# Scores in sixteen 32x32 tiles, values in shared banks, and layer 2's x loaded transposed

### What does this kernel compute?

```python
qkv = (x @ Wqkv + bqkv).reshape(b, n, 3, h, dh)
q, k, v = ...
mask = adj + eye(n) > 0
scores = einsum('bhnd,bhmd->bhnm', q, k) * scale
scores = where(mask, scores, finfo.min)
attn = softmax(scores)
y = einsum('bhnm,bhmd->bhnd', attn, v)
...
x = layernorm(x + (y @ Wproj + bproj))     # layer 1, then the same for layer 2
```

### Which lines change?

Four things change together. (1) K is kept once (`k_t`), and a score product takes 32 rows: sixteen tiles of 32x32, each streaming 64 columns, with the four row groups writing to four PSUM banks; the mask addition reads the first half of each bank. (2) Values are written into the first halves of V's and the projection's banks, now one tensor `ps_vz`; the values wait for the residual addition of the pair before instead of the eviction of `ps_y`. (3) In layer 1, VectorE transposes the 32x32 blocks of each output into `z_t`, which is also stored, to `hidden_t`; layer 2 loads its x from there in four DMAs a pair, already transposed. TensorE's transposes and the identity go. The rows of Wqkv and Wproj, and x_t, are permuted on the host to match. (4) V of the last slots is no longer computed a slot ahead.

```diff
 def scores(par, p):
-    w = HL * NODES
     for g in range(KT):
         for rt in range(RT):                                # RT: 2 -> 4
-            rows, c0 = slice(ROWS * rt, ROWS * rt + ROWS), rt * E + g * w
+            rows = slice(DH * rt, DH * rt + DH)
             for b in range(2):
                 m0 = p * P + b * NODES
                 for nh in range(HALVES):
                     r, n0 = Q * (HALVES * b + nh), m0 + nh * Q
-                    last = nc.tensor.matmul(
-                        ps_s[r:r + Q, c0:c0 + w].rearrange("p (h m) -> p h m", h=HL),
-                        q_t[par][rows, g, n0:n0 + Q], k_x[par][rows, g, :, m0:m0 + NODES],
-                        start=True, stop=True)
+                    last = nc.tensor.matmul(s_of(rt, g)[r:r + Q, :],
+                                            q_t[par][rows, g, n0:n0 + Q], k_t[par][rows, g, m0:m0 + NODES],
+                                            start=True, stop=True)
...
+def s_of(rt, g):
+    return ps_s[:, rt, g * NODES:(g + 1) * NODES]           # ps_s: [P, RT, E], four banks
+def y_of():
+    return ps_vz[:, :, 0:E // 2].rearrange("p b (g n) -> p b g n", g=KT)
...
 # TensorE, slot
-    if not v_ahead(s, 0):
-        values(s, 0)
-    next_x(s)
+    values(s)
...
-    pe.wait_ge(yl_kept, s.count(0) + YL_CREDIT)
+    pe.wait_ge(z_ready, s.count(0) + Z_CREDIT)
...
-    last = nc.tensor.matmul(ps_y[DH * hh:DH * hh + DH, b, g * NODES:(g + 1) * NODES],
+    last = nc.tensor.matmul(y_of()[DH * hh:DH * hh + DH, b, g, :],
...
-    if s.has(1) and v_ahead(s, 1):
-        values(s, 1)
...
-    pe.wait_ge(z_ready, s.count(0) + Z_CREDIT)
-    if s.has(AHEAD) and s.pair(AHEAD)[0] > 0:
-        pe.wait_ge(xt_kept, s.count(AHEAD + 1))
-    dense(ps_zt[:],
+    dense(ps_vz[:, 1, :],
...
 # ScalarE
-    if t < KT:
-        for hl in range(HL):
-            last = nc.scalar.activation(k_x[par][:, t, hl, :], ps_qk[t % 2][:], ACT.Identity,
-                                        scale=half[:, hl:hl + 1], bias=b_kx[:, layer, hl, t:t + 1])
-    else:
-        last = nc.scalar.activation(q_t[par][:, t - KT, :], ps_qk[t % 2][:], ACT.Identity, ...)
+    kept = k_t[par][:, t, :] if t < KT else q_t[par][:, t - KT, :]
+    bias = b_qk[:, layer, (t + KT) % TILES:(t + KT) % TILES + 1]
+    last = nc.scalar.activation(kept, ps_qk[t % 2][:], ACT.Identity, bias=bias)
...
-    if s.pair(AHEAD)[0] > 0:
-        act.wait_ge(t_done, s.count(AHEAD + 1 - PAIRS))
-        keep_xh(par, p, ps_zt)
-    else:
-        act.wait_ge(v_done, s.count(1))
-        act.wait_ge(x_loaded[s.k % 4], s.ring(AHEAD, 4))
-        keep_xh(par, p, x_in[s.k % 4])
+    act.wait_ge(v_done, s.count(1))
+    act.wait_ge(x_loaded[s.k % 4], s.x_ring(AHEAD))
+    keep_xh(par, p, x_in[s.k % 4])
...
 # VectorE, end of a slot
+    if s.has(-1) and s.pair(-1)[0] + 1 < LAYERS:
+        dve.wait_ge(out_ready, s.count(0) + Z_CREDIT)
+        dve.wait_ge(t_stored, s.count(-1, LOADED))
+        nc.vector.transpose(z_t[:], z_out[1 - b][:]).then_inc(zt_ready, 1)
...
 # the DMA queue
+    for c in range(P // Q):                                 # layer 2's x
+        blocks = hidden_t[bass.ds(row, P), c * P:(c + 1) * P].rearrange("(q r) f -> r q f", q=P // Q)
+        sp.dma_start(x_in[b][c * Q:(c + 1) * Q, :].rearrange("r (q f) -> r q f", q=P // Q), blocks
+                     ).then_inc(x_loaded[b], LOADED)
...
+    if s.has(-2) and s.pair(-2)[0] + 1 < LAYERS:
+        sp.wait_ge(zt_ready, s.count(-1))
+        sp.sem_inc(passed, 1)
+        sp.dma_start(hidden_t[bass.ds(s.pair(-2)[1], P), :], z_t[:]).then_inc(t_stored, LOADED)
```

More of the change, by code:

```diff
@@ L48 @@
 HALVES = NODES // Q
-RT = 2
-ROWS = P // RT
-HL = HG // RT
+RT = P // DH
 STAGES = 3
@@ L70, with gnn_kernel @@
 LOADED = 16
-def gnn_kernel(nc, x, x_t, adj, ident, eye, weights, out):
+def gnn_kernel(nc, x, x_t, adj, eye, weights, out):
     ctx = ExitStack()
@@ L87, in gnn_kernel @@
         sources = [x, hidden]
-        t_sources = [x_t, hidden]
+        hidden_t = nc.dram_tensor("hidden_t", [PAIRS * P, E], FP32, kind="Internal").ap()
         targets = [hidden, out]
@@ L101, in gnn_kernel @@
         b_p = sb("b_p", [P, LAYERS, E])
-        idn = sb("idn", [P, P])
         adj_i = sb("adj_i", [P, NODES], INT32)
@@ L111, in gnn_kernel @@
         q_t = [sb(f"q_t{b}", [P, KT, TOK]) for b in range(2)]
-        k_x = [sb(f"k_x{b}", [P, KT, HL, TOK]) for b in range(2)]
-        half = sb("half", [P, HL])
-        b_kx = sb("b_kx", [P, LAYERS, HL, KT])
+        k_t = [sb(f"k_t{b}", [P, KT, TOK]) for b in range(2)]
         v_s = [sb(f"v_s{b}", [P, E]) for b in range(2)]
@@ L121, in gnn_kernel @@
         x_res = [sb(f"x_res{b}", [P, E]) for b in range(2)]
+        z_t = sb("z_t", [P, E])
         z_out = [sb(f"z_out{b}", [P, E]) for b in range(2)]
@@ L130, in gnn_kernel @@
         rstd = sb("rstd", [P, 1])
-        ps_s = pb("ps_s", [P, H * NODES])
+        ps_s = pb("ps_s", [P, RT, E])
         ps_qk = [pb(f"ps_qk{b}", [P, TOK]) for b in range(2)]
[L134 to L138, removed]
+        ps_vz = pb("ps_vz", [P, 2, E])
         const_in = sem("const_in")
@@ L144, in gnn_kernel @@
         res_loaded = [sem(f"res_loaded{b}") for b in range(2)]
+        zt_ready = sem("zt_ready")
+        t_stored = sem("t_stored")
         stored = [sem(f"stored{b}") for b in range(2)]
-        half_set = sem("half_set")
-        kx_bias = sem("kx_bias")
         mask_step = sem("mask_step")
@@ L155, in gnn_kernel @@
         v_done = sem("v_done")
-        t_done = sem("t_done")
         s_done = sem("s_done")
@@ L201, in place @@
         def place(g, hh):
-            return (hh // HL) * (H // RT) + g * HL + hh % HL
+            return hh * KT + g
         class Slot:
@@ L221, in ring, with x_ring @@
                 return self.j * (UNROLL // size * LOADED) + LOADED * c
+            def x_ring(self, plus):
+                layer, _ = self.pair(plus)
+                c = (layer * PAIRS + self.k + plus) // X_RING + 1
+                each = LOADED * (1 if layer == 0 else P // Q)
+                base = 0 if layer == 0 else LOADED * PAIRS // X_RING
+                if not self.fixed or layer == self.layer:
+                    return self.j * (UNROLL // X_RING * each) + base + each * (c - layer * PAIRS // X_RING)
+                return base + each * ((UNROLL * self.j + self.layer * PAIRS + self.k + plus - layer * PAIRS) // X_RING + 1)
             def tiles(self, t):
@@ L258, in run_slots @@
                     between(layer + 1)
-        def y_of(ps):
-            return ps[:, :, 0:E // 2].rearrange("p b (g n) -> p b g n", g=KT)
+        def s_of(rt, g):
+            return ps_s[:, rt, g * NODES:(g + 1) * NODES]
+        def y_of():
+            return ps_vz[:, :, 0:E // 2].rearrange("p b (g n) -> p b g n", g=KT)
         def by_graph(y):
             return y[:].rearrange("p (g b n) -> p b g n", g=KT, b=2)
-        def v_ahead(s, plus):
-            return not s.has(GROUP + plus)
         block = ctx.enter_context(nc.Block())
@@ L282, in load_x @@
             def load_x(layer, row, b):
-                sp.dma_start(x_in[b][:], t_sources[layer][bass.ds(row, P), :]).then_inc(x_loaded[b], LOADED)
+                if layer == 0:
+                    sp.dma_start(x_in[b][:], x_t[bass.ds(row, P), :]).then_inc(x_loaded[b], LOADED)
+                    return
+                for c in range(P // Q):
+                    blocks = hidden_t[bass.ds(row, P), c * P:(c + 1) * P].rearrange("(q r) f -> r q f", q=P // Q)
+                    sp.dma_start(x_in[b][c * Q:(c + 1) * Q, :].rearrange("r (q f) -> r q f", q=P // Q), blocks
+                                 ).then_inc(x_loaded[b], LOADED)
             def load_w(layer, piece):
@@ L316, in _ @@
             sp.dma_start(x_res[0][:], sources[0][0:P, :]).then_inc(res_loaded[0], LOADED)
-            sp.dma_start(idn[:], ident).then_inc(ident_in, LOADED)
             sp.wait_ge(wq_low, 1)
@@ L386, in slot @@
                     if layer > 0:
-                        sp.wait_ge(stored[s.k % 2], s.ring(LOAD - PAIRS, 2, 1))
+                        sp.wait_ge(t_stored, s.count(LOAD - PAIRS + 1, LOADED))
                         sp.sem_inc(passed, 1)
@@ L405, in dense @@
                 return last
[L407 to L410, removed]
             def qk_tile(t, par, count):
@@ L477, in next_scores, with values @@
                     scores(((s.k + 2) // GROUP) % 2, (s.k + 2) % GROUP)
-            def values(s, plus):
-                par, p = ((s.k + plus) // GROUP) % 2, (s.k + plus) % GROUP
+            def values(s):
+                par, p = (s.k // GROUP) % 2, s.p
                 tok = slice(p * P, p * P + P)
-                pe.wait_ge(v_kept, s.count(plus) + V_CREDIT)
-                dense(ps_v[:],
+                pe.wait_ge(v_kept, s.count(0) + V_CREDIT)
+                dense(ps_vz[:, 0, :],
                       lambda r: xt_h[par][:, r, tok], lambda r: xt_l[par][:, r, tok],
```

(54 more changed lines are left out.)

### Where does the old version spend its time?

The page is one execution under the profiler, slowest core; times in us unless marked ns, Lnnn a source line. Parts: engine busy times, 40 slices in busy tenths (PEclk is TensorE's granted clock), DMA queues, the critical chain, the costliest instruction groups (busy, mean ns, idle before and its releaser), DMA issues. The chain is left out here.

```text
span 1786.0 us, 54724 instructions
## 1 busy us (share of the span) xinstructions
PE 1732.1 (97%) x22784; PEld 1384.5 (78%) x22784; DVE 1241.4 (70%) x1684; ACT 574.7 (32%) x785; POOL 684.0 (38%) x784
## 2 busy tenths in 40 slices
PE   6899999999999999999999999999999999999996
PEld 5677777877777777778877777777777877777775
DVE  2777776777777677777777676766767767677675
ACT  5333233333333333333343223332233332333220
POOL 2243343433433433434553343333433333334334
PEclk9999999999999999999999999999999999999998
DMA  6233333333333333334433333333333333333333
GB/s 186 66 92 102 107 95 96 109 98 103 99 100 103 96 104 106 93 106 135 137 109 97 107 90 90 100 101 100 90 93 105 102 91 96 93 112 90 83 86 89
DMA packets 116229, 181.01 MB, mean 101 GB/s; under 512 B 25248, under 2 KB 33568, under 8 KB 116000
## 3 DMA queue, kind: packets, MB, share of 16 engines
q1 hardware_dynamic: 116000, 177.44, 34.4%
HBM read 76.69 MB, written 33.55 MB: 62 GB/s over the span
## 5 line engine op out<-in xcount | busy, mean ns | idle before, releaser
L788 POOL TENSOR_TENSOR e_s<-e_s,row_inv 128x1024 f32<-128x1024 f32 x128 | 261.9, 2046 | 990.1 <-DVE row_inv L665 990.1
L402 PE MATMUL ps_qk<-xt_h,wqk_l 128*128 128x512 f32 x1024 | 420.5, 411 | 14.7 <-DVE xt_l L674 9.6
L404 PE MATMUL ps_qk<-xt_h,wqk_h 128*128 128x512 f32 x1024 | 407.0, 397 | 0.0
L403 PE MATMUL ps_qk<-xt_l,wqk_h 128*128 128x512 f32 x1024 | 406.6, 397 | 0.0
L544 ACT ACTIVATE k_x<-ps_qk,b_kx,half 128x512 f32<-128x512 f32 x256 | 184.8, 773 | 226.2 <-PE ps_qk L404 223.7
L402 PEld LDWEIGHTS ps_qk<-xt_h,wqk_l 128*128 128x128 f32 x1024 | 193.7, 189 | 64.4 <-DVE xt_l L674 9.6
L404 PEld LDWEIGHTS ps_qk<-xt_h,wqk_h 128*128 128x128 f32 x1024 | 193.7, 189 | 46.6
L556 ACT ACTIVATE e_s<-e_s 128x1024 f32<-128x1024 f32 x128 | 135.9, 1061 | 282.0 <-DVE e_s L656 282.0
L403 PEld LDWEIGHTS ps_qk<-xt_l,wqk_h 128*128 128x128 f32 x1024 | 194.1, 190 | 41.1
L669 DVE STREAM_TRANSPOSE t_p<-e_s 128x512 f32<-128x512 f32 x256 | 167.1, 691 | 81.0 <-POOL e_s L788 76.8
L402 PE MATMUL ps_zt<-wp_h,y_l 128*128 128x512 f32 x512 | 206.5, 403 | 9.1 <-DVE y_l L771 7.9
(11 more groups left out here) (46 smaller groups left out, 2187.8 us busy)
## 6 DMA issues: line engine op xcount, KB each, us to landing
p_t<-t_p SPq DMA_DIRECT2D x1024, 64.0 KB, 2.0
x_in<-x_t SPq DMA_DIRECT2D x64, 256.0 KB, 2.8
x_res<-x SPq DMA_DIRECT2D x64, 256.0 KB, 2.8
hidden<-z_out SPq DMA_DIRECT2D x64, 256.0 KB, 2.2
x_in<-hidden SPq DMA_DIRECT2D x64, 256.0 KB, 2.8
x_res<-hidden SPq DMA_DIRECT2D x64, 256.0 KB, 2.8
out<-z_out SPq DMA_DIRECT2D x64, 256.0 KB, 2.2
w_stage<-wqkv SPq DMA_DIRECT2D x12, 512.0 KB, 6.2
```

What stands on the lines that cost most here:

```text
L402: nc.tensor.matmul(ps, lhs_l(t), rhs_h(t), start=(t == 0), stop=False)
L403: nc.tensor.matmul(ps, lhs_h(t), rhs_l(t), start=False, stop=False)
L404: last = nc.tensor.matmul(ps, lhs_h(t), rhs_h(t), start=False, stop=(t == KT - 1))
L788: nc.gpsimd.tensor_tensor(e, e, row_inv[:].unsqueeze(2).to_broadcast([P, H, NODES]), ALU.mult).then_inc(normed, 1)
```

### What were the times without the change?

| | before |
|---|---|
| median of 3 runs | 1791.97 us |
| the profiled execution | 1787.8 us, span 1786.0 us |
| TensorE matmul busy | 1732.1 us, 97% |
| weight load busy | 1384.5 us, 78% |
| VectorE busy | 1241.4 us, 70% |
| ScalarE busy | 574.7 us, 32% |
| GpSimd busy | 684.0 us, 38% |
| mean granted TensorE clock | 0.991 |

### Faster or slower?

Change in run time: +7.5%.

| | before | after |
|---|---|---|
| median | 1791.61 us (4 runs) | 1926.80 us (4 runs, 1921.01 to 1928.64) |
| ratio | | 1.0755, 95% interval 1.0733 to 1.0778 |
| profiled span | 1786.0 us | 1926.8 us |
| TensorE matmul busy | 1732.1 us, 97% | 1819.7 us, 94% |
| mean granted TensorE clock | 0.991 | 0.959 |

The change made the kernel 135 us slower. The page of the kernel after: span, busy time and instructions, and the instruction packets (number, MB).

The account below looks back on a forecast made before the run. TensorE was taken to bound the kernel from end to end. From 1792 us, less 38 for the transposes, plus up to 13 for scores and tile-shape changes, it forecast 1768 us, range 1735 to 1815.

Parts of the forecast that it names:

- The step that failed: Scores: sixteen tiles issue about twice as fast as eight, 128 x 6 to 7 ns, some 0.85 us a pair.
- The strongest way to the other side: Scores: 128 x 10 to 12 ns plus shape change, 0.4 to 0.7 us more a pair; slower by over 0.2%: 0.30.
- the transposes were to give 38 us: Layer 2: TensorE's transposes go, 38.3 us, all on the path.
- the other engines' extra work, the shared banks and the new loads: Layer-1 VectorE transpose and store, finer layer-2 loads: move nothing, other engines have slack; shared banks add no binding wait.

### Why was the prediction wrong?

The forecast was 1768 us, 1735 to 1815; it came out at 1926.80. The main cause is the form of the scores: 64 products of 64 columns in place of 32 of 128, thus 128 score instructions a pair in place of 64. With the scores alone put back, and all else of the change kept, the kernel took 1769.26 us, 157.5 us less; and with the new 32x32 tiles and four banks kept but half as many, twice as wide products it took 1766.94 us. So it is the number of instructions, and not the tiles or the banks.

Those 157.5 us come in three parts, from the profiles of the kernel after and of the one with the scores put back:

- **The rate.** In three slots of four the scores hold TensorE for 1.41 instead of 0.95 us a pair. In the fourth they stand behind the values, and take 1.48 us up to the next product instead of 1.15. That is 0.46 x 96 + 0.33 x 32 = 55 us. The step that failed was "issue can go at about 4 ns a load; I therefore take the 12 ns as set by the eight tiles, and sixteen tiles as about twice as fast". It inferred the cause of a rate from the first 0.1 us of a burst; in the same trace, after the first sixteen loads none started for 0.06 us (608.10 to 608.16). Sixteen tiles ran 64-column products at 1.41 us / 128 = 11 ns each, where eight run the values' 64 columns at 12 ns. What sets these 11 to 12 ns was not isolated; that twice the tiles do not halve them is shown.
- **Gaps inside the bursts.** TensorE stood idle for 54.2 us within values and 12.6 us within scores, in stops of up to 3.2 us, waiting for nothing but issue; with the scores put back there are none. The prediction had no such term. The gaps also came up in the kernel before when nothing but its score products was cut in two, and went, to 1.8 us, when the changed kernel issued the same instructions in bursts of at most 256. What the engine waited for is the next packet of instructions: each of the 33 stops of over 1 us ended 1.15 to 1.58 us after one landed, though they come only every 7.3 us. Packets hold 16,384 bytes, about 269 instructions by the totals, and gaps that follow one another in the loop lie 512 instructions apart. The Trainium skill, page "Runtime: NRT & Kernel Launch", section "Instruction fetch mechanics", says that instructions come in blocks of 16 KiB, 256 each, fetched while the block before is executed. The trace agrees in the size of its packets. The page calls the cost of crossing a block mostly hidden; here it was not hidden in 33 of the 126 bursts of 384 loads and matmuls. Why it was those bursts and not the others, and what passes between the landing and the next product, no run isolates.
- **The lower clock behind the gaps.** After a gap of 1.81 us dense products started 0.42 us apart instead of 0.23. The mean granted clock is 0.959, against 0.986 with the scores put back. Counted over the spans, (1 - 0.959) x 1926.8 less (1 - 0.986) x 1767.6 is 79 - 25 = 54 us, an upper bound, since part of it lies in idle time.

The three add up to 55 + 67 + 54 = 176 us for a difference of spans of 1926.8 - 1767.6 = 159 us. The excess is known: the kernel with the scores put back waits some 18 us longer for other engines and loads, 8 of them for the low part of the values' result.

The 1.48 and 1.15 us of the rate come from these lines (start us, length, line, instructions [idle before]), scores behind values without a gap, first in the kernel after, then with the scores put back; there the next product waits 0.17 us more, which is among the 18:

```profile
603.50 1.55 PE L437 MATMUL ps_s<-k_t,q_t 32*32 32x64 f32 x128
604.98 0.50 PE L412 MATMUL ps_vz<-wp_h,y_l 128*128 128x512 f32 x1
...
570.98 1.15 PE L440 MATMUL ps_s<-k_x,q_t 64*32 64x128 f32 x64
572.30 0.50 PE L414 MATMUL ps_vz<-wp_h,y_l 128*128 128x512 f32 x1 [0.17 <-DVE y_l L761]
```

The strongest way to the other side that the prediction named, small products issuing no faster than the values do now, was the right mechanism for the first part, and its 51 to 90 us hold the 55. It gave 1805 to 1840 us because it priced the rate alone.

The gain was over-sized too: the transposes were to give 38 us, their busy time. The kernel with the scores put back was 21 us faster than before, at a ratio of 0.9882. The busy time counts the end of each transpose, during which the next product already runs. In the kernel before, the starts give what they held TensorE for:

```profile
1108.00 0.60 PE L409 MATMUL ps_zt<-idn,x_in 128*128 128x128 f32 x4
1108.36 0.48 PE L402 MATMUL ps_qk<-xt_h,wqk_l 128*128 128x512 f32 x1
1108.68 0.40 PE L403 MATMUL ps_qk<-xt_l,wqk_h 128*128 128x512 f32 x1
```

The four transposes of a pair take 0.36 us to the next start, or 0.53 us where scores follow (16 of the 64 pairs), 26 us in all, and the dense product behind them takes 0.32 instead of 0.23 us to its next, 4 us more over 48 pairs. So the term was worth 30 us at most and not 38. By spans the gain was 1786.0 - 1767.6 = 18 us, and the rest lies within what came back: waits of 47.2 instead of 44.2 us and, mostly in the last slots, a mean clock of 0.986 instead of 0.991, at most (1 - 0.986) x 1767.6 - (1 - 0.991) x 1786.0 = 9 us. There TensorE waits 14.0 us in place of 1.6 for the low part of the values' result; V is no longer computed a slot ahead in them.

That the other engines' extra work, the shared banks and the new loads move next to nothing held to within those few microseconds.

### What carries over to other kernels?

Count instructions when tiles get smaller: here twice the tiles with half the columns each were twice the instructions, and a burst of small products can be bound by their rate: 11 ns each in sixteen tiles, 12 ns in eight. A long burst of short instructions can also stop the engine until the next instruction packet has come, and the stop is paid again in clock behind it. To tell such a stop from others, lay its end beside the landings of the instruction packets. Breaking the burst with long products removed both here, but each break cost about 0.2 us, and one order of the pieces held another engine for longer than it saved. The start of a burst is no evidence of its steady rate, and the busy time of a group is not what taking it out gives back: for both, read first start to next start.

### What did the runs show of the hardware?

- 64-column fp32 score instructions ran at 11 ns each in sixteen 32x32 tiles and at 13 ns (1.71 us / 128) in eight 64x32 tiles; 128-column ones at 16 ns (1.00 us / 64) in sixteen and 15 ns (0.95 us / 64) in eight.
- The Trainium skill, page "TensorE: Matmul & The Clock Gate", section "Why this matters for your kernels", gives a measured speed-up of 10.6 for sixteen 32x32 tiles at 512 columns. No run here has 512-column small tiles; at 64 and 128 fp32 columns sixteen tiles gave little or nothing over eight.
- A change from dense to small products or back costs about 0.1 us: 0.31 to 0.34 us between starts at such a border, where dense products start 0.23 us apart. That the tile shape is the cause is not shown: behind the old transposes, which have the shape of the dense products, it was 0.32 us too (1108.36 to 1108.68).
- TensorE's stops for issue ended 1.15 to 1.58 us after an instruction packet landed, in all 33 stops of over 1 us after the change. The six of 0.5 to 1.2 us in the kernel before ended 1.23 to 1.46 us after one.
- Stops of 1.2 to 3.2 us for issue brought the lower granted clock behind most of them, 27 of 33, in a kernel that otherwise keeps TensorE over 94% busy. Behind six of 1.2 to 2.0 us it stayed at its upper level: one stop of 1.81 us (from 1502.72) was followed by a clock of 0.50, another of 1.81 us (from 1382.97) by 1.00.
